# Gate logits of a sparse FFN from a float32 matmul to three float16 matmuls on hi/lo halves

**Profiler page.** The page is one execution under the profiler, slowest core; times in us unless marked ns, Lnnn a source line. Parts: engine busy times, 40 slices in busy tenths (PEclk is TensorE's granted clock), DMA queues, the critical chain, the costliest instruction groups (busy, mean ns, idle before and its releaser), DMA issues. The chain is left out here.

```text
span 2132.4 us, 30862 instructions
## 1 busy us (share of the span) xinstructions
PE 1999.2 (94%) x9312; PEld 927.9 (44%) x9312; DVE 1509.6 (71%) x3436; ACT 1151.1 (54%) x2411; POOL 941.1 (44%) x1136
## 2 busy tenths in 40 slices
PE   4999999999999999999999999967999999999995
PEld 1444444444444444444444444423444444444442
DVE  5476555576655467655557665567999999999993
ACT  3544333354343444433335433324888888888885
POOL 1223121232121222222023211123899999999998
PEclk9999999999999999999999999987999999999998
DMA  5344333443442334434344332450123223223322
GB/s 159 70 113 103 82 90 80 99 109 85 109 96 76 76 91 115 101 82 93 79 96 112 84 91 57 116 149 25 55 95 99 85 84 108 86 85 94 99 75 70
DMA packets 305419, 195.91 MB, mean 92 GB/s; under 512 B 228194, under 2 KB 244706, under 8 KB 305252
## 3 DMA queue, kind: packets, MB, share of 16 engines
q1 hardware_dynamic: 305252, 193.93, 34.7%
HBM read 82.69 MB, written 58.72 MB: 66 GB/s over the span
## 5 line engine op out<-in xcount | busy, mean ns | idle before, releaser
L540 PE MATMUL psum<-hT,w_hi 128*128 128x512 f16 x1536 | 458.2, 380 | 29.9 <-DMA cw_b<-convw 29.9
L540 PE MATMUL psum<-v,pT 128*128 128x512 f16 x1632 | 362.6, 379 | 4.2 <-DMA pT<-phl 4.2
L540 PE MATMUL psum<-kT,qT 128*128 128x512 f16 (+3 forms) x1920 | 363.4, 347 | 0.0
L540 PE MATMUL psum<-hT,w_lo 128*128 128x512 f16 x768 | 291.8, 380 | 0.0
L699 ACT ACTIVATE raw<-psum,bqkv_s 128x512 f32<-128x512 f32 x192 | 131.4, 684 | 242.1 <-PE psum L540 241.4
L540 PEld LDWEIGHTS psum<-kT,qT 128*128 128x128 f16 x1920 | 180.8, 98 | 175.4
L1171 POOL TENSOR_SCALAR ve<-mv 128x1 f32<-128x1 f32 x64 | 20.5, 320 | 507.2 <-DVE mv L960 506.7
L1125 DVE MAX8 c<-cut 128x8 f32<-128x512 f32 x384 | 244.0, 675 | 0.0
L540 PEld LDWEIGHTS psum<-v,pT 128*128 128x128 f16 x1632 | 159.1, 98 | 194.2 <-issue 5.6
L540 PEld LDWEIGHTS psum<-hT,w_hi 128*128 128x128 f16 x1536 | 150.2, 98 | 203.9 <-DMA cw_b<-convw 29.9
L710 ACT ACTIVATE sS<-sS,nm 128x128 f32<-128x128 f32 (+7 forms) x64 | 76.9, 1201 | 286.2 <-DVE nm L934 286.2
(11 more groups left out here) (113 smaller groups left out, 3713.1 us busy)
## 6 DMA issues: line engine op xcount, KB each, us to landing
xg<-x SPq DMA_DIRECT2D x64, 256.0 KB, 5.3
xr<-x SPq DMA_DIRECT2D x64, 256.0 KB, 3.0
x_scratch<-xr SPq DMA_DIRECT2D x64, 256.0 KB, 2.3
h_scratch<-hb SPq DMA_DIRECT2D x64, 256.0 KB, 3.0
h<-h_scratch SPq DMA_DIRECT2D x64, 256.0 KB, 3.6
x<-x_scratch SPq DMA_DIRECT2D x64, 256.0 KB, 2.9
out<-zn SPq DMA_DIRECT2D x64, 256.0 KB, 3.2
xc_scratch<-xcT SPq DMA_DIRECT2D x64, 128.0 KB, 2.1
```

The costliest lines, as they stand in the source:

```text
L540: mm = nc.tensor.matmul(outp, stat(a), mov(c), start=(n == 0 and k == 0), stop=(n == total - 1 and k == 2))
```

**Starting point.**

| quantity | value |
|---|---|
| time, median of 3 runs | 2134.97 us (2134.25 to 2137.48) |
| the profiled execution | 2134.25 us, span 2132.4 us |
| PE busy over the span | 1999.2 us (94%) |
| DVE busy | 1509.6 us (71%) |
| ACT busy | 1151.1 us (54%) |
| POOL busy | 941.1 us (44%) |

**Reference program.**

```python
xc = jnp.einsum('ngf,gf->ng', x2d.reshape(n, g, 4), conv_w) + conv_b        # g = 128
xn = (xc - mean) * rsqrt(var + BN_EPS) * gamma + beta                       # over all 8192 rows
logits = gelu(xn) @ lin_w.T + lin_b                                         # 128 -> 512, twice (out, in)
score = softmax(logits)
s_v, s_i = top_k(score, 32)
# out branch: (x @ weight) kept at s_i_out, times s_v_out
# in branch:  (x kept at s_i_in, times s_v_in) @ weight
y = out_branch + in_branch + bias
```

**Patch.** The logits' float32 matmul becomes three float16 matmuls. The weight is scaled by 256 and split once: ScalarE writes the float16 hi part, VectorE the remainder, both during the end of the attention. The GELU output is scaled by 32 and split for each group of four tiles: ScalarE copies it to float16 (128x1024), and VectorE subtracts that from the scaled value (one instruction of 128x1024, put between two steps of the ranking of the third tile of a group; for the first group in two pieces ahead of everything else). The GELU buffer itself is now single and the float16 pairs are double. The logits in PSUM are larger by 8192, which the exponentials undo with their scale operand.

```diff
@@ -41,6 +41,7 @@
 S_SCALE = 1.0 / (A_SCALE * A_SCALE * float(np.sqrt(np.float32(D))))
 V_DOWN = 1.0 / W_SCALE
 O_GAIN = P_SCALE * A_SCALE
+L_DOWN = 1.0 / (A_SCALE * W_SCALE)
 FF_SCALE = W_SCALE * W_SCALE
 
 
@@ -216,7 +217,7 @@
             def sc(name, shape, dt):
                 return bctx.enter_context(nc.sbuf_tensor(name, shape, dt))
             fw = sc("fw", [P, 2, C, D], F16)
-            lw = sc("lw", [P, 2, D], F32)
+            lw = sc("lw", [P, 2, 2, D], F16)
             lb = sc("lb", [2, 2, D], F16)
             lb_raw = sc("lb_raw", [2, 2, D], F32)
             lb_hi = sc("lb_hi", [2, 2, D], F16)
@@ -224,6 +225,7 @@
             ffb_b = sc("ffb_b", [P, D], F32)
             nid = sc("nid", [P, P], F16)
             wstage = sc("wstage", [P, C, D], F32)
+            lstage = sc("lstage", [P, 2, D], F32)
             xcg = sc("xcg", [P, 2, GROUP, 2, P], F32)
             h2 = sc("h2", [P, 4, D], F32)
             x1 = sc("x1", [P, 4, D], F32)
@@ -232,7 +234,8 @@
             bn_sc = sc("bn_sc", [P, 2], F32)
             bn_bi = sc("bn_bi", [P, 2], F32)
             warm = sc("warm", [P, 1], F32)
-            xa = sc("xa", [P, 2, GROUP, 2, P], F32)
+            xa = sc("xa", [P, GROUP, 2, P], F32)
+            xaT = sc("xaT", [P, 2, 2, GROUP, 2, P], F16)
             h2T = sc("h2T", [P, 2, 2, C, P], F16)
             xsT = sc("xsT", [P, 2, 2, C, P], F16)
             ex = sc("ex", [P, 4, 2, D], F32)
@@ -347,7 +350,7 @@
         LAG_IN, LAG_Z, LAG_STAT, LAG_NORM, LAG_OUT = 2, 3, 4, 5, 6
         TOP_STEPS = 2 * (2 * (TOPK // 8) - 1)
         lin_in, ffw_in = sem("lin_in"), sem("ffw_in")
-        lb_ok, fw_hi = sem("lb_ok"), sem("fw_hi")
+        lw_hi, lb_ok, fw_hi = sem("lw_hi"), sem("lb_ok"), sem("fw_hi")
         lin_lo, fw_lo = sem("lin_lo"), sem("fw_lo")
         bn_stat, bn_ok_b = sem("bn_stat"), sem("bn_ok_b")
         xc_in = [sig(f"xc_in{n}", 16) for n in range(2)]
@@ -355,6 +358,8 @@
         x1_in = [sig(f"x1_in{n}", 16) for n in range(4)]
         out_st = [sig(f"out_st{n}", 16) for n in range(2)]
         gelu_ok = sig("gelu_ok")
+        xa_hi = sig("xa_hi")
+        xa_lo = sig("xa_lo")
         lg_ps = sig("lg_ps")
         mx_ok = sig("mx_ok")
         nmx_ok = sig("nmx_ok")
@@ -508,7 +513,7 @@
                         transpose_p(GROUP * g)
                     if H == PREP:
                         sp.wait_ge(vo_lo.sem, vo_lo.at(TS - 1))
-                        for dst, src in ((lw[:], linw), (lb_raw[:], linb), (nid[:], negid)):
+                        for dst, src in ((lstage[:], linw), (lb_raw[:], linb), (nid[:], negid)):
                             sp.dma_start(dst, src).then_inc(lin_in, 16)
                         sp.dma_start(wstage[:], ffw.rearrange("(c p) n -> p c n", p=P)).then_inc(ffw_in, 16)
                         sp.dma_start(ffb_b[:], ffb).then_inc(ffw_in, 16)
@@ -617,16 +622,18 @@
                             conv_transposes(*at)
 
                 pe.wait_ge(lin_in, 16 * 3)
-                pe.wait_ge(lin_lo, 1)
+                pe.wait_ge(lin_lo, 2)
 
                 def logits(n):
 
                     slot, j = (n // GROUP) % 2, n % GROUP
-                    pe.wait_ge(gelu_ok.sem, gelu_ok.at(gelu_at(n)))
+                    pe.wait_ge(xa_lo.sem, xa_lo.at(gelu_at(n)))
                     for s in range(2):
                         need(pe, ex_ok, 2 * n - 2 + s)
                         nc.tensor.matmul(L_BANK[s], ones[:], lb[:, s, :], start=True, stop=False)
-                        nc.tensor.matmul(L_BANK[s], xa[:, slot, j, s, :], lw[:, s, :], start=False, stop=True).then_inc(lg_ps.sem, 1)
+                        for k, (a, c) in enumerate(((0, 0), (0, 1), (1, 0))):
+                            mm = nc.tensor.matmul(L_BANK[s], xaT[:, slot, a, j, s, :], lw[:, s, c, :], start=False, stop=(k == 2))
+                        mm.then_inc(lg_ps.sem, 1)
 
                 def transposed(src, bank, signal):
                     for c in range(C):
@@ -792,6 +799,7 @@
                         conv_out(due(H, 4))
                     if H == PREP + 1:
                         act.wait_ge(lin_in, 16 * 3)
+                        nc.scalar.activation(lw[:, :, 0, :], lstage[:], ACT.Copy, scale=W_SCALE).then_inc(lw_hi, 1)
                         nc.scalar.activation(lb_raw[:], lb_raw[:], ACT.Copy, scale=W_SCALE).then_inc(lb_ok, 1)
                         act.wait_ge(lb_ok, 1)
                         nc.scalar.activation(lb_hi[:], lb_raw[:], ACT.Copy).then_inc(lb_ok, 1)
@@ -804,25 +812,31 @@
                 def gelu(k, j0, j1):
 
                     slot = k % 2
+                    n = gelu_at(GROUP * k + j0)
                     act.wait_ge(xc_in[slot].sem, xc_in[slot].at(k // 2))
-                    need(act, lg_ps, 2 * GROUP * (k - 1) - 1)
+                    if j0 == 0:
+                        need(act, xa_lo, n - 1)
                     for s in range(2):
-                        i = nc.scalar.activation(xa[:, slot, j0:j1, s, :], xcg[:, slot, j0:j1, s, :], ACT.Gelu, bias=bn_bi[:, s:s + 1],
+                        i = nc.scalar.activation(xa[:, j0:j1, s, :], xcg[:, slot, j0:j1, s, :], ACT.Gelu, bias=bn_bi[:, s:s + 1],
                                                  scale=bn_sc[:, s:s + 1])
                     i.then_inc(gelu_ok.sem, 1)
+                    act.wait_ge(gelu_ok.sem, gelu_ok.at(n))
+                    need(act, lg_ps, 2 * GROUP * (k - 1) - 1)
+                    nc.scalar.activation(xaT[:, slot, 0, j0:j1].rearrange("p t s n -> p (t s n)"),
+                                         xa[:, j0:j1].rearrange("p t s n -> p (t s n)"), ACT.Copy, scale=A_SCALE).then_inc(xa_hi.sem, 1)
 
                 def exponentials(n):
                     for s in range(2):
                         i = 2 * n + s
                         act.wait_ge(mx_ok.sem, mx_ok.at(i))
-                        nc.scalar.activation(nmx[:, s:s + 1], m8[:, s, 0:1], ACT.Copy, scale=-1.0).then_inc(nmx_ok.sem, 1)
+                        nc.scalar.activation(nmx[:, s:s + 1], m8[:, s, 0:1], ACT.Copy, scale=-L_DOWN).then_inc(nmx_ok.sem, 1)
                     for s in range(2):
                         i = 2 * n + s
                         act.wait_ge(nmx_ok.sem, nmx_ok.at(i))
-                        nc.scalar.activation(e8[:, s, :], m8[:, s, :], ACT.Exp, bias=nmx[:, s:s + 1]) \
+                        nc.scalar.activation(e8[:, s, :], m8[:, s, :], ACT.Exp, bias=nmx[:, s:s + 1], scale=L_DOWN) \
                             .then_inc(e8_ok.sem, 1)
                         need(act, sel_ok, i - 8)
-                        nc.scalar.activation(ex[:, n % 4, s, :], L_BANK[s], ACT.Exp, bias=nmx[:, s:s + 1],
+                        nc.scalar.activation(ex[:, n % 4, s, :], L_BANK[s], ACT.Exp, bias=nmx[:, s:s + 1], scale=L_DOWN,
                                              accum_out=den[:, n % 2, s:s + 1]).then_inc(ex_ok.sem, 1)
 
                 def half(k, before, bank, dst, after):
@@ -1087,7 +1101,10 @@
                             if n == 0:
                                 late(H, (0, bias_o))
                     if H == PREP + 3:
-                        nc.vector.memset(ones[:], -1.0 / W_SCALE)
+                        dve.wait_ge(lw_hi, 1)
+                        nc.vector.scalar_tensor_tensor(lw[:, :, 1, :], lstage[:], W_SCALE, lw[:, :, 0, :], ALU.mult, ALU.subtract) \
+                            .then_inc(lin_lo, 1)
+                        nc.vector.memset(ones[:], -A_SCALE)
                         dve.wait_ge(lb_ok, 2)
                         nc.vector.scalar_tensor_tensor(lb[:], lb_hi[:], idn[0:2, 1:2], lb_raw[:], ALU.mult, ALU.subtract) \
                             .then_inc(lin_lo, 1)
@@ -1102,6 +1119,12 @@
                     i = nc.vector.bn_aggr(bn_mv[:, s, :], bn_all[:, :, s, :])
                 i.then_inc(bn_stat, 1)
 
+                def gelu_lo(n, slot, j0, j1):
+                    dve.wait_ge(xa_hi.sem, xa_hi.at(n))
+                    hi, lo = (xaT[:, slot, a, j0:j1].rearrange("p t s n -> p (t s n)") for a in range(2))
+                    nc.vector.scalar_tensor_tensor(lo, xa[:, j0:j1].rearrange("p t s n -> p (t s n)"), A_SCALE, hi, ALU.mult,
+                                                   ALU.subtract).then_inc(xa_lo.sem, 1)
+
                 def largest(n):
 
                     for s in range(2):
@@ -1137,11 +1160,15 @@
                         next_eight(3, s, c8[:, s, 1, :], cut[:, s, 1, :])
                     for s in range(2):
                         remove(4, s, cut[:, s, 0, :], c8[:, s, 1, :], cut[:, s, 1, :])
+                    if n % GROUP == 2 and n // GROUP + 1 < TS // GROUP:
+                        gelu_lo(n // GROUP + 2, (n // GROUP + 1) % 2, 0, GROUP)
                     for s in range(2):
                         next_eight(5, s, c8[:, s, 2, :], cut[:, s, 0, :])
                     for s in range(2):
                         remove(6, s, rest[:, n % 2, s, :], c8[:, s, 2, :], cut[:, s, 0, :])
 
```

(2 more changed lines are left out.)

**Predicted.** The prediction took VectorE to bound the second stage: 2135 us before, plus 18 us for 15 VectorE subtractions, minus 2 us at the start, with TensorE's saving off the path, gave 2151 us, range 2145 to 2157.

**After the run.** Change in run time: +1.2%.

| | before | after |
|---|---|---|
| time, median | 2135.12 us (2134.25 to 2137.48, 4 runs) | 2160.75 us (2159.65 to 2160.97, 4 runs) |
| the profiled execution | 2134.25 us, span 2132.4 us | 2158.10 us, span 2156.3 us |

The change makes the kernel slower by 25.6 us: the ratio is 1.0117, 95% interval 1.0100 to 1.0135. The prediction was 2151 us (2145 to 2157): the direction is right, the loss is 9.6 us larger and outside the range.

What follows compares the result with a forecast made beforehand.

Steps and rivals of the forecast that it cites:

- VectorE bounds the stage: Second stage: VectorE is the limit, busy for all 100 of 100 us, with a tile taking 10.10 us of its own instructions.
- TensorE's saving is off the path: Second-stage logits: 0.44 us freed a gate, about 56 us over 64 tiles, gains nothing because VectorE waits for no logits.
- the subtraction costs 1.2 us each, 18 us in all: VectorE, each later group: one added 128x1024 subtraction, 15 in all, length derived from 2431 ns at 2048 elements and 680 at 512.
- ScalarE's copy costs nothing: ScalarE, after the GELU: the new copy, about 1 us, should be done before VectorE wants its result, so no wait.
- The start: First tile: two small splits join its chain, but its matmuls run at clock 0.50; 1 to 2 us gain credited in all.
- The split of the weights: End of attention: splitting the weights falls where attention's matmuls hide it.

**Why the prediction had the direction right and the size wrong.**

**The main cause of the loss.** The change adds one two-input VectorE instruction of 128x1024 and one ScalarE copy of 128x1024 to each group of four tiles, in a stage in which VectorE and GpSimd were both full: four tiles took VectorE 40.40 us and GpSimd 40.52 us. In the changed kernel four tiles take both of them 42.27 us. On VectorE, 1.13 of the added 1.87 us are the instruction's own time and 0.73 are its wait for the GpSimd addition that runs when it starts. On GpSimd, 0.94 us are a wait for a ScalarE eviction that now stands behind the copy, and 0.86 us a wait for the VectorE instruction. From the fourth tile to the last there are 14 such instructions: 14 x 1.13 = 15.8 us of work and 9.8 us of waiting, 25.6 us. The trace has 25.5 us there, and the kernel became 25.6 us slower (the two profiled executions differ by 23.9, as the new one is 1.6 us shorter behind the last tile).

**That VectorE bounds the stage: right, but not alone.** It was busy for all 100 of 100 us before and after. The prediction looked at the idle time of TensorE (7 us) and ScalarE (14.7 us) and passed over GpSimd's 95.26 busy us in the same stretch. Its missing 5 us are mostly the short gaps between its instructions; its cycle was as long as VectorE's.

**That TensorE's saving is off the path: right.** With the activation split added to the kernel before and the logits left in float32 it took 2161.8 us, against 2160.75 us with float16 logits. The saving was also smaller than forecast, since three float16 matmuls of a gate are recorded with 0.82 us against 1.13, not 0.69. TensorE now stands idle for 2.96 us in each group before it gets ScalarE's result, and in 9 of the 14 groups between 1500 and 2100 us its granted clock then falls to 0.50 for a while. In the changed kernel that costs nothing: from one group's GELU to the next it is 42.24 to 42.29 us where it fell and 42.26 to 42.28 us where it stayed at 1.00.

**That the subtraction costs 1.2 us each, 18 us in all: this is the step that failed.** The length was taken from places in the attention where GpSimd was mostly idle (2431 ns at 2048 elements, 680 ns at 512). Taken alone it was right (1.22 us recorded, 1.13 us of VectorE's time): with GpSimd's two additions beside it cut to one column the same instruction took 1.22 to 1.36 us, and four tiles 41.46 us. Beside GpSimd's full additions it took 1.93 to 1.97 us in 13 of 15 groups, and the GpSimd instruction behind it 2.13 us instead of 1.27. A one-input MAX8 over the same 1024 columns, in the same place beside the same additions, took 1.23 to 1.37 us. So it is the second input from SBUF that meets GpSimd, and 15 of them cost 26.8 us of VectorE's time, not 18. The Trainium skill says this on its page "SBUF — State Buffer", in "Who interferes with whom": a DVE instruction with two SBUF inputs contends with a GpSimd instruction that reads SBUF, one with at most one such input (outside the 2-port modes) does not. The trace agrees, with 1.95 against 1.23 to 1.37 us. The Trainium skill, on the same page in the same section, calls this an exclusive lock in which the engine that issues first has the shared ports for its whole instruction. The trace agrees with that as well: the VectorE instruction ended 1.08 us after GpSimd's addition had ended, and GpSimd's next addition 1.13 us after the VectorE instruction. Which of the two is recorded as long depends on the phase: with the split added to the kernel before and float32 logits kept, 11 of 15 took 1.23 to 1.26 us while GpSimd's addition took up to 2.42 us, and the kernel was no faster (2161.8 us).

**That ScalarE's copy costs nothing: wrong as well, by a way that was not looked at.** VectorE indeed never waited for the copy's result in the loop. But the copy (1.06 us) stands ahead of ScalarE's eviction of the next tile, GpSimd waits 0.94 us for that in each group, and GpSimd had no such time to spare. With VectorE's split cut to 8 columns and the copy left whole, the kernel still took 2155.9 us; with the copy cut and the split whole 2154.1 us; with both cut 2138.1 us, where the kernel before took 2135.2 (2136.5 beside the first of these). Against the kernel with both cut, each addition alone costs 16 to 18 us, both together 22.6: they overlap. With the copy whole, the split cut and GpSimd's work made lighter, four tiles took 40.46 us in every group and 2125.6 us in all, so the copy's price is paid on GpSimd. The two are coupled the other way too: with the copy cut, the split's recorded length fell from 2.1 to 1.22 us after six groups, while GpSimd's addition beside it went up to 2.21 to 2.25 us. GpSimd, without its wait for ScalarE, had room for that, and four tiles took 41.53 us, VectorE's own work.

**Why cutting VectorE's instruction gives so little back.** With it gone and the copy left whole, GpSimd should need 40.52 + 0.94 = 41.46 us for four tiles. In the groups in which TensorE's clock stayed at 1.00 it is that, 41.49 to 41.51 us. In those in which it fell after the pause of 2.98 us, it is 41.63 to 42.04 us, and 43.23 to 43.28 us where it fell for longest (twelve matmuls over 5 us instead of 2.75). The trace has the waits in this order: ScalarE's next eviction waits for TensorE, and GpSimd for ScalarE. In the full change GpSimd is late by its 0.86 us at that place, does not wait there, and loses nothing to the clock.

**The start: nearly right.** It was credited with 1 to 2 us. One wait of 0.98 us near 1483 us did go away. The third tile's largest-eight came 0.16 us later than before and the fourth tile's reciprocal 0.03 us later, with the first 1.13 us instruction already behind it: a gain of about 1 us. The split of the weights cost nothing that shows there.

**What stays open.** With both additions cut the kernel is 3.0 us above the one before (ratio 1.0012, 1.0002 to 1.0022). Its slow groups are those in which TensorE's clock fell (41.1 us against 40.6), but no run held the clock up to show it as the cause. Why the clock falls in one group and not in another with the same pause is not shown, nor is why the two streams settle at another phase when the logits stay float32. Executions of one kernel differ by up to 8 us, the slower ones at a lower mean granted clock; only one execution of each kernel has a trace, so that this is the same effect is not shown.

**What to carry to other kernels.**

Where one engine is busy all the time, measure the cycle of each other engine as well (distance between two of its instructions some tiles apart): one that is equally long bounds the kernel too, and whatever delays it, even a copy on a third engine, costs as much as work on the busiest. A duration for a new VectorE instruction with two SBUF inputs should come from a place where GpSimd is at work; beside a full GpSimd stream, expect the two to hold each other up. Where two engines can hold each other up, look at the lengths on both: the wait can stand in either's record. Relieving only one of two equal streams gives back little, as the runs with one addition cut show. And compare traces group by group before naming a cause when executions of one kernel differ: here 41.4 and 42.0 us stood side by side in one trace.

**What was not expected of the hardware.**

The wait of a two-input VectorE instruction for GpSimd is no idle time in the trace: the instruction is recorded from its start, 1.95 us instead of 1.22, and VectorE looks 100% busy. Its length drifts by group (1.22, 1.59, then 1.93 to 1.97 us) as the phase between the two engines moves. TensorE's clock fell after its idle stretch in the new kernel; windows of the profile after (start and end, length in us, busy us of TensorE, of its weight loads, of VectorE, ScalarE and GpSimd, granted clock, DMA share, GB/s):

```profile
1645.00:1645.50 0.50, 0.00 (x0) 0.00 (x0) 0.50 (x2) 0.50 (x2) 0.50 (x1) 1.00 0.98 311
1645.50:1646.00 0.50, 0.00 (x0) 0.00 (x0) 0.50 (x2) 0.50 (x2) 0.24 (x1) 0.52 1.01 184
...
1648.50:1649.00 0.50, 0.50 (x3) 0.18 (x2) 0.50 (x1) 0.50 (x1) 0.50 (x1) 0.56 0.00 0
1649.00:1649.50 0.50, 0.50 (x4) 0.26 (x3) 0.50 (x1) 0.50 (x1) 0.42 (x2) 1.00 0.00 0
```

From 1643.1 to 1646.0 TensorE did nothing; the granted clock went to 0.50 (1.2 GHz) at about 1645.5 and came back to 1.00 (2.4 GHz) near 1649. Twelve matmuls in that time took 3.58 us instead of 2.75. In the kernel before the same pause was 1.26 us long and the clock stayed at 1.00. Where this fall costs time, it does so two engines further on, at GpSimd: some 0.5 us a group in the kernel with both additions cut, nothing in the changed kernel, and nothing where GpSimd's additions were cut.
